# Second half of the split queries written in the second block, first unit's operands loaded in the first

## What was changed

The two writes of query pieces 2 and 3 leave the first block and are issued in the second, behind the second unit's operands and the third unit's compressed operands. The 13 operand transfers of unit 0 leave the head of the second block and are issued in the first, behind the compressed keys. The helper that writes a piece moves to module level; nothing else differs.

```diff
--- before.py
+++ after.py
@@ -202,6 +202,13 @@
 
 
 Q_ORDER = [(0, 0), (0, 1), (1, 0), (1, 1)]
+
+
+def write_queries(sp, S, A, i, parts):
+
+    f, n = Q_ORDER[i]
+    sp.dma_start(S["qd"][:, f * P:f * P + P, GRP * n:GRP * n + GRP].rearrange("s p t -> p s t"),
+                 parts).then_inc(A["s_qd"][f], 16)
 
 
 def project_a(nc, sems, G, I, S):
@@ -342,25 +349,21 @@
                     sp.dma_start(S["kd"][:, :, GRP * n:GRP * n + GRP].rearrange("s p t -> p s t"),
                                  ksplit[:, n]).then_inc(s_kd, 16)
 
-                def write_queries(i):
-
-                    f, n = Q_ORDER[i]
+                for i in range(2):
                     sp.wait_ge(pool.sem, pool.at(0, f"rl{i}"))
-                    sp.dma_start(S["qd"][:, f * P:f * P + P, GRP * n:GRP * n + GRP].rearrange("s p t -> p s t"),
-                                 parts(i)).then_inc(A["s_qd"][f], 16)
-                write_queries(0)
-                write_queries(1)
+                    write_queries(sp, S, A, i, parts(i))
 
                 sp.wait_ge(A["s_qd"][0], 32)
                 sp.wait_ge(A["s_c"], 16 * (5 + UNIT_ROWS))
                 sp.wait_ge(A["s_clear"], 2)
                 load_compressed(sp, I, S, A, 0)
-                write_queries(2)
 
                 sp.wait_ge(dve.sem, dve.at(0, "cklo"))
                 for row, part in enumerate(K_PARTS):
                     sp.dma_start(A["Kc"][DA * row:DA * row + DA], cks[:, part]).then_inc(A["s_cmp"], 16)
-                write_queries(3)
+
+                sp.wait_ge(A["s_kd"], 32)
+                load_unit(sp, I, S, A, 0)
                 sp.wait_ge(s_vs, 32)
                 sp.wait_ge(A["s_cmp"], 16 * 6)
                 sp.wait_ge(A["s_vc"], 16 * 2)
@@ -885,8 +888,6 @@
                                          mT2[GA * QT * i:GA * QT * (i + 1), s, :]).then_inc(s_m2, 16)
 
 
-                sp.wait_ge(A["s_kd"], 32)
-                load_f(0)
                 load_c(1)
                 bias_rows(0)
                 comp_max_rows(0)
@@ -895,6 +896,8 @@
                 sp.wait_ge(s_kr, 16 * 2 * (NBUF - 1))
                 load_f(1)
                 load_c(2)
+                for i in range(2, 4):
+                    write_queries(sp, S, A, i, G["late"][:, i - 2])
                 fine_and_window_max(0)
                 bias_rows(1)
                 comp_max_rows(1)
```

## The program it belongs to

```python
def attn_a(x, w_qkv, ...):                 # B=4, S=1024, DIM=256; 32 heads, 8 kv heads, DH=8
    qkv = x @ w_qkv
    q, k, v = ...                          # split; q grouped 4 to a kv head
    kb = k in blocks of 16 + k_pos; vb = v in blocks of 16 + v_pos
    ck = relu(kb @ k_cw1 + k_cb1) @ k_cw2 + k_cb2          # compressed keys
    cv = relu(vb @ v_cw1 + v_cb1) @ v_cw2 + v_cb2
    csim = q @ concat(mem_ck, ck).T * SCALE                # masked by ck_last
    c_out = softmax(csim) @ concat(mem_cv, cv)
    imp = softmax(csim[..., 1:].mean over the 4 grouped heads)
    sel_vals, sel_idx = top_k(imp, 8)                      # blocks chosen for the fine part
    rq, rk = rope(q), rope(k)
    f_out = softmax(rq @ rk[chosen blocks + own].T) @ v[same blocks]
    s_out = softmax(rq @ rk[window of 64].T) @ v[window]
    return (g0 * c_out + g1 * f_out + g2 * s_out) @ w_out

x = x + attn_a(layernorm(x), ...)
x = x + ffn(layernorm(x), ...)
x = x + attn_b(layernorm(x), ...)
x = x + ffn(layernorm(x), ...)
```

## Where the time went without the edit

| | us |
|---|---|
| time, median of 3 runs | 769.2 (766.72 to 771.98) |
| profiled execution, its own time | 766.72 |
| its span, slowest core (0) | 765.2 |
| spans of the 8 cores | 763.0 to 765.2 |
| busy: PE / DVE / ACT / POOL | 633.5 / 499.7 / 392.2 / 93.8 |
| PE waits for `K<-kd` at L955, once | 16.1 |
| DVE waits for PE at L1221, twice between 50 and 115 | 11.0 |

### Profiler output for the unedited kernel

The page is one execution under the profiler, slowest core; times in us unless marked ns, Lnnn a source line. Parts: engine busy times, 40 slices in busy tenths (PEclk is TensorE's granted clock), DMA queues, the critical chain, the costliest instruction groups (busy, mean ns, idle before and its releaser), DMA issues. The chain is left out here.

```text
span 765.2 us, 19931 instructions; the slowest of 8 cores (763.0 to 765.2 us)
## 1 busy us (share of the span) xinstructions
PE 633.5 (83%) x6504; PEld 354.0 (46%) x6504; DVE 499.7 (65%) x1148; ACT 392.2 (51%) x718; POOL 93.8 (12%) x211
## 2 busy tenths in 40 slices
PE   2962567999999999999999988689475799998667
PEld 2521423545455454545545443478333445443156
DVE  3585399878888888888875843164546877771042
ACT  1346241666666666666676678332240266666521
POOL 3271200100302111030201112002000000000000
PEclk9985568999999999999999999799788799999979
DMA  8666453522213533331410000260023104000000
GB/s 191 151 166 117 87 68 61 73 54 42 61 27 51 121 53 83 63 63 26 61 30 5 2 3 2 71 136 1 0 58 74 42 1 96 1 3 1 1 0 28
DMA packets 29342, 41.59 MB, mean 54 GB/s; under 512 B 11192, under 2 KB 21784, under 8 KB 27576
## 3 DMA queue, kind: packets, MB, share of 16 engines
q1 hardware_dynamic: 29180, 40.28, 26.0%
q0 software_dynamic: 64, 0.03, 0.1%
HBM read 29.83 MB, written 5.77 MB: 47 GB/s over the span
## 5 line engine op out<-in xcount | busy, mean ns | idle before, releaser
L1141 ACT ACTIVATE A_probs<-A_psum 128x512 f32<-128x512 f32 x384 | 218.9, 601 | 115.4 <-PE A_psum L1044 61.9
L1225 DVE TENSOR_REDUCE A_max<-A_psum 128x1 f32<-128x512 f32 (+3 forms) x304 | 186.6, 651 | 34.6 <-PE A_psum L970 17.0
L965 PE MATMUL A_psum<-K,Q 128*128 128x512 bf16 (+3 forms) x384 | 113.0, 336 | 10.3 <-DVE A_max L1225 8.2
L2287 DVE TENSOR_REDUCE B_max<-B_psum 128x1 f32<-128x512 f32 x128 | 81.0, 684 | 22.7 <-PE B_psum L2135 21.9
L2269 ACT ACTIVATE B_probs<-B_psum 128x512 f32<-128x512 f32 x128 | 71.9, 596 | 44.1 <-PE B_psum L2135 43.4
L1044 PE MATMUL A_psum<-Q,K 128*128 128x512 bf16 x256 | 92.6, 381 | 2.0 <-ACT A_probs L1141 1.9
L1084 PE MATMUL A_psum<-A_probs,Vf 128*32 128x256 f32 x1024 | 71.6, 386 | 0.0
L965 PEld LDWEIGHTS A_psum<-K,Q 128*128 128x128 bf16 x384 | 34.7, 98 | 65.0 <-issue 49.6
L1221 DVE TENSOR_REDUCE A_max<-A_psum 128x4 f32<-128x512 f32 x64 | 41.2, 685 | 25.6 <-PE A_psum L955 25.6
L2135 PE MATMUL B_psum<-B_Kb,B_Q 128*128 128x512 bf16 (+3 forms) x128 | 45.0, 352 | 10.3 <-PEq L1785 6.2
L2135 PE MATMUL B_psum<-B_Q,B_Kb 128*128 128x512 bf16 (+3 forms) x128 | 42.5, 339 | 5.7 <-ACT B_probs L2269 5.1
(11 more groups left out here) (287 smaller groups left out, 1090.0 us busy)
## 6 DMA issues: line engine op xcount, KB each, us to landing
Q<-qd SPq DMA_DIRECT2D x48, 128.0 KB
Q<-A_biasT SPq DMA_DIRECT2D x8, 512.0 KB, 4.4
Qc<-qd SPq DMA_DIRECT2D x48, 64.0 KB
B_Dk<-in_b_dk SPq DMA_DIRECT2D x8, 384.0 KB
K<-kd SPq DMA_DIRECT2D x48, 48.0 KB
qd<-p_split SPq DMA_DIRECT2D x2, 768.0 KB, 3.8
qd<-w_late SPq DMA_DIRECT2D x2, 768.0 KB, 5.5
B_Q<-qbd SPq DMA_DIRECT2D x24, 64.0 KB, 2.2
```

Source lines behind the costliest of these rows:

```text
L965: last = nc.tensor.matmul(o[:, g, :], Q[p][:, 0, g0 + g, P * t:P * t + P], K[p][:, 0, PAD + lo:PAD + lo + n], start=(g == 0), stop=True, s ...
L1141: nc.scalar.activation(probs[:, k % NP, :], psum[:, SCORE_BANK + k % SCORES, :], ACT.Exp, scale=SCALE_A).then_inc(s_p, 1)
L1225: op = nc.vector.reduce_max(dst, src[:, 0:ng * n].rearrange("p (g k) -> p g k", g=ng), AX)
L2287: nc.vector.reduce_max(mx[:, kh, g, qt:qt + 1], src, AX).then_inc(s_rf, 1)
```

## Expected

The prediction took the stretch to be bound by a latency chain, not an engine. Its terms, 769.2 us less 6 for the earlier transpose plus 0.5 for the moved writes, gave 763.7 us, range 759.5 to 768.5.

## Measured

The edit saved 0.7% of the run time.

The changed kernel took 764.49 us (median of 12 runs, 762.35 to 779.27), the kernel before 771.2 us in its 12 runs. Both sets hold runs in which the cores of a die were granted a lower clock, so the ratio is taken without these: 0.993, 95% interval 0.9911 to 0.995, or about 5.4 us of 769 saved, 0.7%. The profiled execution took 766.2 us; its slowest core is core 1 with 764.7 us, the other seven end at 758.4 to 761.3.

A forecast was written before the change was run, and what follows sets the result against it.

The forecast's parts named there:

- The bound: Start of the second block: a latency chain, not an engine, with TensorE waiting 16.13 us for the first unit's 13 operand loads.
- What the writes ahead cost: Second block's head: of 20.5 us to the landing, 5.5 are the query write in front, so the loads need 15.
- this term: First block: the six issues of compressed keys, 5.93 us before, start about 0.5 us sooner without a write and end near 60.
- The later block: Block boundary: 13 loads take 4.4 us to issue, SyncE leaves near 64.5, the second block starts about 2.5 us late.
- What ends last: Second block: loads land near 75 to 76, the selection ends last near 79, the transpose comes near 81.5, 6 us earlier.
- What the moved writes cost later: Behind the second unit's loads: the writes need about 11 us of queue time ahead of rows of maxima, charged up to 0.5 us.
- The strongest way to a slower kernel: First block ends 4 to 5 us later, loads land near 84, writes delay the second unit some 3 us: about 772 us.
- The carry to the end: Rounds behind the first transpose: they start earlier as a whole, so the 6 us gain should last.
- The sum: Whole kernel: 769.2 us less 6 at the transpose plus 0.5 for the moved writes gives 763.7 us.

## Review

### Why the prediction was right

**Main cause.** The loads of the first unit start and land earlier, and the second block's chain (window maxima, bias transpose, the rounds of scores behind it) had been waiting for them. Counted from the first write of keys, as means of 8 cores, their issue moved from 24.4 to 20.8 us, their landing from 44.0 to 38.4, and the first bias transpose from 47.2 to 41.9. With the loads moved alone the transpose came 3.5 us earlier, with the writes moved alone 1.8 us earlier, with both 5.2 us earlier. The kernel went from 771.2 to 764.49 us, ratio 0.993 (0.9911 to 0.995). The split into two parts rests on these traces: by time the loads moved alone gave 0.9985 of before (0.9948 to 1.0021) and the writes moved alone 0.9987 (0.9938 to 1.0035), too wide to tell.

**The bound.** The prediction took the stretch for a chain of waits that ends with TensorE's 16.13 us for 13 transfers. This held: that wait fell to 7.51 us on core 0 and the rounds moved with it.

**What the writes ahead cost: mis-sized.** It was said that the loads take 20.5 us, of which 5.5 are a write of 768 KB in front of them, so that 15 remain. Measured, they take 17.6 us in the changed kernel and 18.9 us with the writes moved alone, against 19.6 before; the write in front is worth about 0.7 us by that run. The 5.5 us are the median of two writes, counted from their issue. One by one, on core 0 from 54.7 to 55.2 us and from 61.3 to 61.8, they are these:

```profile
qd<-w_late SPq DMA_DIRECT2D x1, 768.0 KB, 7.3
qd<-w_late SPq DMA_DIRECT2D x1, 768.0 KB, 3.8
```

The one directly in front of the loads is the second: 3.8 us, and it had been issued 2.46 us before them, which leaves 1.3. The DMA rates of before, from 63.8 to 84.4 us in 40 slices of 0.5 us, show the same:

```profile
DMA  9844909470909090087044651815454457367254
GB/s 350 253 95 143 111 0 127 48 80 0 127 0 127 0 255 0 0 64 64 0 64 64 64 64 16 111 16 64 40 99 92 80 111 143 80 103 111 48 95 95
```

Two slices at 350 and 253 GB/s, then 95, 143 and 111: what was left of the write in front was gone about 1 us after the loads were issued. The rest of the 20 us is the loads' own rate. Over the landing stretch of the changed kernel, core 0, 60.7 to 77.9 us, the packets of this queue kept the 16 DMA engines busy half of the time:

```profile
q1 hardware_dynamic: 454, 1.46, 50.4%
```

Twelve of the 13 loads write 8 rows each, and the Trainium skill, page "DMA: Bandwidth & Descriptors", section "Why a DMA increments its semaphore by 16 and not by 1", says that a transfer is spread over the largest number of engines up to 16 that divides both sides' row counts, which would be 8 here; the 50.4% agrees with it, though no run varied the rows. Why the same transfers take 17.6 us from within the first block and 18.9 us from the head of the second, with no write ahead in either, stays open.

**What the writes cost instead.** They held SyncE. With a write ahead, the six issues of compressed keys took 5.74 to 5.93 us on core 0, without it 4.19; so the loads went out at 20.8 us in the changed kernel and at 22.4 with the loads moved alone, at the same 17.6 us of transfer. The prediction had this term: it put the end of those issues near 60 us on core 0 of before, where the first key write is at 39.05, that is 21 behind that write; it came at 20.3.

**The later block.** It was said that 13 issues in the first block delay the second by 2.5 us. Measured 2.4 (24.9 to 27.2). With the six loads into K put back at the head of the second block it was 0.2, so the cause is SyncE's issues. The delay is about half of what the 13 issues take (4.83 us on core 0, 5.4 as the mean), because three things in front of the block's end got shorter: the issues of the compressed keys end 2.1 us earlier (22.4 to 20.3), the last query write's issue of 0.4 us is gone, and so is a wait. In the kernel before SyncE's last issue ended at 61.73, and then it waited for the compressed keys to land, as the row of its waits on core 0 shows:

```profile
SPq L365 <- DMA A_Kc<-c_cks: 1.6, 1, 1.6
```

That wait is 0.5 to 1.6 us long on the 8 cores, 0.9 as the mean. So SyncE was through at 63.3, and TensorE began at 64.25, 0.9 us later. In the changed kernel that wait is gone, SyncE was through at 65.53, and TensorE began at 66.62, 1.1 us later. The prediction counted from the last issue (61.7 to 64.5) and didn't have this wait.

**What ends last.** It was said that VectorE's first selection of blocks would end last, near 79 us, and the loads at 75 to 76; set on core 0 of before (key write at 39.05) they came at 78.3 and 77.4. With its 3.2 us of window matmuls the landing sets the transpose on three cores (0, 2 and 3), the selection on the other five, where the transpose follows it by 2.3 us. The transpose was put at 81.5, 42.5 behind the key write, and came at 41.9. The mis-sized transfer hardly showed: with the landing out of the way the selection (39.3) would have put the transpose at 41.6, by estimate 0.3 us earlier. The prediction had the selection end last, so its error of 2.6 us in the transfer moved the transpose by little.

**What the moved writes cost later: nothing seen.** Up to 0.5 us was charged. With the writes put behind the next rows of maxima the rounds' first exponential came at the same 84.4 us, and with them ahead of the second unit's loads at 84.7, with no wait for those operands. The prediction gave both together about 11 us of queue time. On core 0 of the changed kernel they landed 6.9 and 23.2 us after their issues, and TensorE's only wait for a transfer until 140 us was 0.8 us for the rows of maxima, within the none to 1.1 us of the cores before. The strongest way to a slower kernel, in which they hold up the second unit, did not occur in either place.

**The carry to the end.** Of 5.2 us at the transpose 4.9 remained at the first exponential and 4.1 in the profiled spans (mean of the cores); by the timed runs it is 5.4 with an interval from 3.8 to 6.8. Between the first and the last exponential of the rounds the changed kernel took 350.6 us and before 349.6. The granted TensorE clock, as means of the cores, was 0.84 of full speed in the changed kernel from 120 to 140 us and 0.88 before from 125 to 145 us, where the rounds begin in each (stretches partly at 1.2 GHz and partly at 2.4), and 1.00, that is 2.4 GHz, in the stretches read behind them in both. This fits a loss of some 0.8 us (an estimate: 0.04 of 20), but it was not tested.

**The total: partly luck.** The sum had 6 us less at the transpose and 0.5 us more for the moved writes, so 5.5 us. The 6 were counted from core 0 of before, whose transpose at 87.55 us was the latest of all cores, 48.5 behind the key write against 47.2 as the mean; on core 0 itself the transpose came 7.7 us earlier, as the mean 5.2. A gain put 0.8 us above the mean and a charge of 0.5 us that no trace shows nearly cancel.

### What to carry to other kernels

When transfers head a block and an engine waits for all of them, issue them at the end of the block before; what this costs is the issuing engine's time there, less what falls away in front of them and what it would have waited there; here 5.4 us of issues (mean of the cores) started the next block 2.4 us late. Don't subtract the whole landing time of a transfer in front: look at that very transfer and not at a median, at how long ago it was issued, and at the rates when yours begins. And once the first wait is halved, look for the chain next to it (here the selection) before moving more.

### What the runs showed of the hardware

- TensorE's first matmul of the second block came 0.9 to 1.2 us after SyncE was through with the first, on every core of the kernel before, of the changed kernel and with the loads moved alone. SyncE counts as through at the end of its last issue plus, in the kernel before, its wait of 0.5 to 1.6 us for the landing of the compressed keys. With the writes moved alone it was 1.3 to 1.4 us; what came last there is open.
- A write of 768 KB issued behind the 13 loads left their transfer unchanged (17.6 us with it and without it). The Trainium skill, page "DMA: Bandwidth & Descriptors", section "Queues, rings and completion order", says that on each DMA engine a ring's descriptors are consumed in order; the trace agrees with it.
- Odd cores issued more slowly than even ones: the 13 loads took 5.7 to 6.0 us on the odd cores of the changed kernel and 4.5 to 5.4 us on the even ones, and the second block started at 28.1 on the odd cores against 26.4 on the even ones, behind the key write.
